# Fourteen products of the identity with 512 constant columns ahead of the attention pipeline

### Which function is being tuned?

```python
x = x + _L0_xattn_ref(_layernorm(x), ctx, ctx, mask, Wq, bq, Wk, bk, Wv, bv, Wo, bo)   # 16 heads of 8, 77 keys
x = x + _L0_ffn_ref(_layernorm(x), centroids, ln_g, ln_b, w1, b1, w2, b2)              # 8 experts, hidden 512
x = x + _L1_xattn_ref(_layernorm(x), ctx, ...)   # 3 rounds of slot attention with a GRU cell
x = x + _L1_ffn_ref(_layernorm(x), ...)          # 8 experts, hidden 512

def _L0_xattn_ref(query, key, value, mask, ...):
    Q, K, V = (_split_heads(v @ W + b) for each of query, key, value)
    scores = einsum('bhqd,bhkd->bhqk', Q, K) / sqrt(HEAD_DIM)
    scores = where(mask == 0, -1e9, scores)
    out = einsum('bhqk,bhkd->bhqd', softmax(scores), V)
    return merge_heads(out) @ Wo + bo
```

### What was edited?

TensorE's program gets fourteen products behind its waits at the end of the prologue, each with the 128x128 identity as the stationary operand and 512 columns of the constants as the moving one, float32, written to PSUM bank 3. Nothing reads what they write; the first attention step's scores overwrite it. No wait or semaphore is added.

```diff
             pe.wait_ge(ld_const, 32)
             pe.wait_ge(v_ready, NG)
             pe.wait_ge(ld_w1, 48)
+            for _ in range(14):
+                nc.tensor.matmul(bank[3][:], ident, consts[:, 0:512], start=True, stop=True)
 
             def p_turn(b, par, q):
```

### Where does the old version spend its time?

How to read it: one execution, slowest core, us unless ns; L and a number is a source line. 1 busy time by engine, 2 the same in 40 slices (tenths; PEclk the granted TensorE clock), 3 DMA queues, 4 the chain that set the end, 5 groups by cost and what they waited for, 6 DMA issues and landing times.

```text
span 572.3 us, 8350 instructions
## 1 busy us (share of the span) xinstructions
PE 429.3 (75%) x2334; PEld 336.0 (59%) x2335; DVE 294.9 (52%) x760; ACT 242.4 (42%) x566; POOL 152.0 (27%) x230
## 2 busy tenths in 40 slices
PE   4489999999999748699914887878876800799900
PEld 4268888888888622699812544546454700699900
DVE  3455454564554263254428788887888640244302
ACT  1154434444344305344514477786766210355400
POOL 4131211212211146111055032231312046111054
PEclk9855555555555559799975799999999555799965
DMA  8393000000000001400212600000000001410123
GB/s 258 85 332 141 1 1 0 0 0 0 1 2 1 0 25 50 106 21 17 56 46 68 270 1 0 1 1 0 0 0 1 0 24 50 107 37 0 56 69 92
DMA packets 27743, 27.43 MB, mean 48 GB/s; under 512 B 2288, under 2 KB 25543, under 8 KB 27207
## 3 DMA queue, kind: packets, MB, share of 16 engines
q1 hardware_dynamic: 24565, 21.85, 11.8%
q0 software_dynamic: 2048, 4.20, 2.5%
q10 hardware_dynamic: 1106, 1.09, 0.6%
HBM read 17.23 MB, written 9.18 MB: 46 GB/s over the span
## 4 chain that ended last, share of the span: by engine, by line
PE 53%; issue 21%; POOL 12%; DVE 7%; DMA 3%; ACTq 2%; ACT 1%; POOLq 0%; SPq 0%; DVEq 0%
PE psum L1106 12%; PE psum L437 9%; PE psum L426 8%; PE psum L1090 7%; POOL xs L368 5%; PE psum L1126 4%; POOL f_all L374 3%; PE psum L1162 2%; POOL sq L615 2%; POOL dd L620 2%; ACTq L642 2%; PE psum L1164 1%; PE psum L434 1%; DMA ctxT_all<-in_ctxT_all 1%; PE psum L1064 1%
## 5 line engine op out<-in xcount | busy, mean ns | idle before, releaser
L467 ACT ACTIVATE hidT<-psum,w_up 128x128 f32<-128x128 f32 x184 | 52.9, 367 | 87.7 <-PE psum L426 87.7
L1106 PEld LDWEIGHTS psum<-v_rows,pT 128*128 128x128 f32 (+1 forms) x320 | 71.4, 331 | 2.5
L1106 PE MATMUL psum<-v_rows,pT 128*128 (+4 forms) x320 | 71.9, 380 | 0.0
L437 PE MATMUL psum<-weights,hidT 128*128 x368 | 53.5, 288 | 0.0
L426 PE MATMUL psum<-xtT,w_up 128*128 128x128 f32 x368 | 52.4, 289 | 0.5 <-DVE xtT L486 0.3
L426 PEld LDWEIGHTS psum<-xtT,w_up 128*128 128x128 f32 x368 | 48.0, 204 | 1.1 <-DVE xtT L486 0.6
L437 PEld LDWEIGHTS psum<-weights,hidT 128*128 128x128 f32 x368 | 44.8, 192 | 3.1
L1090 PE MATMUL psum<-consts,probs 128*128 128x128 f32 (+1 forms) x160 | 45.4, 429 | 0.0
L660 ACT COPY pT<-psum 128x512 f32<-128x512 f32 (+1 forms) x48 | 23.1, 482 | 50.8 <-PE psum L1090 50.8
L620 POOL TENSOR_TENSOR dd<-hT,nn 128x512 f32<-128x512 f32 x12 | 21.4, 1780 | 86.0 <-ACT nn L760 86.0
L580 POOL TENSOR_TENSOR x<-wo_sb,xbo 128x128 f32<-128x128 f32 x16 | 7.3, 455 | 131.1 <-ACT wo_sb L684 131.1
(11 more groups left out here) (198 smaller groups left out, 834.5 us busy)
## 6 DMA issues: line engine op xcount, KB each, us to landing
weights<-in_wf SPq DMA_DIRECT2D x4, 2060.0 KB, 13.2
xs<-zero SPq DMA_DIRECT2D x2, 1472.0 KB, 9.6
ys<-tile_rows SPq DMA_DIRECT2D x4, 512.0 KB, 3.2
tile_rows<-xs SPq DMA_DIRECT2D x2, 960.0 KB, 6.9
tile_rows<-xs SPq DMA_DIRECT2D x2, 512.0 KB, 4.0
out<-f_all SPq DMA_DIRECT2D x4, 256.0 KB, 2.3
x_all<-in_x SPq DMA_DIRECT2D x1, 768.0 KB, 9.7
xh_all<-in_mask ACTq DMA_DIRECT2D x1, 616.0 KB, 5.2
```

The lines of the kernel that those rows point to most:

```text
L437: last = nc.tensor.matmul(y, hidT[1 - p][:, c, :], weights[:, bass.ds(e, 1), W_2 + c * D:W_2 + (c + 1) * D].rearrange("p o f -> p (o f)"), ...
L467: last = nc.scalar.activation(hidT[p][:, c, :], hidden(p, c), ACT.Silu if l else ACT.Relu, bias=w_up[q][:, W_B1 + c:W_B1 + c + 1])
L1106: last = nc.tensor.matmul(bank[6][:, h * HV:(h + count) * HV].rearrange("p (h c) -> p h c", c=HV), pT[(par + q) % 2][0:rows_c, c - lo, :], ...
```

### What were the times without the change?

| | |
|---|---|
| median of 3 runs | 568.65 us (568.07 to 573.54) |
| profiled execution, its own time | 574.09 us |
| its span | 572.3 us |
| mean granted TensorE clock | 0.735 of full speed |
| PE busy | 429.3 us (75%) |
| PEld busy (weight load) | 336.0 us (59%) |
| DVE busy | 294.9 us (52%) |
| ACT busy | 242.4 us (42%) |
| POOL busy | 152.0 us (27%) |

### What was predicted before the run?

Nothing was bound by TensorE where the change acts, but attention behind it was, at 1.2 GHz. Base 568.65 us plus 6.5 of overrun less 0.9 given back by full clock made 574.2 us, range 567 to 577.

### Did it help?

The kernel now needs 0.93% more time.

| | before | with the fourteen products |
|---|---|---|
| median of 15 runs each | 573.54 us (567.91 to 574.14) | 577.84 us (572.82 to 579.32) |
| ratio | | 1.0093, 95% interval 1.0058 to 1.0128 |
| profiled execution, its own time | 574.09 us | 579.32 us |
| its span | 572.3 us | 577.5 us |
| mean granted TensorE clock | 0.735 | 0.744 |

The change costs 0.93%, some 5.3 us (0.0093 x 573.54), within 1%; the two medians are 4.3 us apart, the two profiled executions 5.2. One thing is needed to read the medians: the runs of the kernel before lie in two groups, six from 567.9 to 569.7 us and nine from 573.5 to 574.1. The runs with the change begin 4.9 us above the lowest of before and end 5.2 us above the highest.

What follows compares the result with a forecast made beforehand.

Steps and rivals of the forecast that it cites:

- The size of the change: Whole kernel: fourteen products add 6.5 us of delay, less 0.9 us given back at the start of attention.
- 12.0 - 5.5 = 6.5 us: End of prologue: fourteen products last 12.0 us in TensorE's 5.5 us wait, so the first transposition starts 6.5 us later.
- What full clock gives back at the start of attention: First two attention products at full clock give back 0.6 us, VectorE's and ScalarE's first rows some 0.3 more.
- rows ready ahead: Start of attention: VectorE's and ScalarE's first rows, ready ahead, give back some 0.3 us.
- The time: Whole kernel: 568.65 + 6.5 - 0.9 = 574.2 us, range 567 to 577.
- The loss of the clock: Behind the first scores TensorE's 1.71 us wait grows above 2 and the clock falls; then the same steps as before.
- The other side: Attention: full clock survives the hole and holds sixteen steps, 46 us won, 522 us; faster by over 1% had 0.17.
- The length of a full-clock step: Attention's sixteen steps, 9.8 us each, would shrink to about 6.5 us if the full clock held.

### Why was the prediction right in the change and wrong in the time?

**The main cause.** The fourteen products last 12.0 us, and TensorE had only 5.5 us to spare where they stand. The overrun pushes all of the pipeline back: the first routing product behind attention starts 5.03 us later, and the kernel measures 0.93% (0.58 to 1.28) longer. That the overrun is the cost, and not the products as such, is shown by the kernel with six of them, 5.3 us that fit: its ratio to the kernel before is 1.000 (0.996 to 1.004).

**The size of the change** was forecast as 6.5 us of overrun less 0.9 given back, 5.6 us on a base of 568.65; 5.3 us were measured by the ratio, 4.3 by the medians. The mechanism of the term 12.0 - 5.5 = 6.5 us held. In the pair of traces the first transposition is 5.52 us later, less than 6.5, because the prologue's last products before the fourteen happened to start 0.82 us earlier there (16.95 against 17.77 us), and the fourteen joined them 0.17 us before their modelled end. Over six traces of this kernel and its variants that start lies between 16.95 and 18.13 us, whatever the change, so one pair of traces gives the delay to about 1 us. In the other pair, both with plain products in place of transposes, the fourteen moved the first transposition by 6.26 us. What full clock gives back at the start of attention was put at 0.6 us for the products and 0.3 us for rows ready ahead; the two traces show 0.48 us in all, so that the agreement of 5.6 with 5.3 owes something to luck: both terms were too large in this pair and their misses offset each other in part. The 0.3 us were not there: the wait for qT was 0.46 us as before, since each of these waits is for an answer to a product of TensorE itself.

**The time** was forecast as 568.65 + 6.5 - 0.9 = 574.2 us and failed at the first term of this sum, 568.65 us for the kernel before. That was the median of three runs (568.07, 568.65, 573.54), two of which came from the lower of two groups; over fifteen runs the median is 573.54 us, 4.9 us more. The measured 577.84 us lies 0.84 us above the range of 567 to 577, which was laid around a base from the lower group. The profiled execution's own 574.09 us stood in the table and said as much: 574.09 + 5.6 is 579.7, and the profiled execution with the change took 579.32. Which group the median falls in is in part a matter of the draw: nine of these fifteen runs are in the upper one, but only four of thirteen and one of seven in the two later sets of runs of the same kernel, whose medians were 569.17 and 569.18 us.

**The loss of the clock** was right. It was forecast that the hole in TensorE's work behind the first scores, 1.71 us before, grows beyond 2 us and takes the full clock away: it became 2.59 us, with the clock at 0.74 and then 0.50 from 35 us on.

**The other side**, full clock held through attention's sixteen steps for 522 us, was given little weight, on the ground of that hole and of 40 us of work at 0.50 without a pause. With that hole filled by three more products the clock lasted one more step and fell, and the kernel took 577.26 us against 569.18 before on that chip. What raised the clock was not an early start but other work: with plain products in place of the transposes of the probabilities, and no fourteen, the kernel took 540.22 us against 569.17, clock 0.88 from 80 to 160 us. The Trainium skill says so in "TensorE: Matmul & The Clock Gate", "Part 4: PE-mode transpose": a transposition is not counted as busy in the way that a product is. These runs agree with it, 0.50 with transposes and 0.88 with products, though a product is also the longer work (a group of four takes 2.08 us at 1.2 GHz, four transposes 1.12), and no run parts the two. Nor did transposes rule the full clock out: it read 1.00 for up to 6 us in steps that have them. The length of a full-clock step, 6.5 us in the forecast, was 6.86 us for the one early step measured with transposes (1.39 us of it a wait), and 7.3 to 7.6 us with the slower products.

### What carries over to other kernels?

Work that only keeps an engine warm is free as long as it ends before the wait that it fills would have ended; size it by that wait (six products, 5.3 us for a hole of 5.5), and what overruns is paid in full. Free is not useful: these six won nothing that the runs show. Before buying a warm start, look at what follows. If a long stretch is busy without a pause and still shows the low clock, its own work deserves the first try: here a start at full clock was lost in the first hole, and with that hole filled within a step or so, while other instructions for the same result raised the clock. And take the base from as many runs as can be had, with the profiled execution's own time as one more of them.

### What did the runs show of the hardware?

- TensorE busy without a pause is not enough for its clock. 80 us at 40.00 of 40.00 stayed at 0.50 with ten transposes and ten products of 18 to 27 columns with V in each step; the same step with plain products for these transposes ran at 0.88. How much the short products with V take away was not tried.
- In such work the clock comes and goes by itself: 1.00 from 36 to 39 us and 0.50 at 46 us in the kernel with six products, with no hole over 0.51 us between 36 and 47 us. Kernels in which it does so differ from run to run: 537.29 to 547.04 us with plain products, and two groups 5 us apart in the kernel before. The mean granted clock of single runs goes with these groups: of thirteen runs on one chip the four from 573.33 to 574.37 us had 0.732 to 0.735, the nine from 568.23 to 569.30 us 0.738 to 0.748. The one trace of that kernel, 574.09 us with 0.735, reads 0.50 all the way from 26 to 200 us; that with six products, 569.3 us with 0.748, has two spells of 1.00 in attention and reaches routing 4.66 us earlier. So a spell or two of full clock in attention is the likely difference of the groups; no run of the kernel before from the lower group has a trace that would show it.
- Early in the span the granted clock on record may not be the one that TensorE had. In the prologue it reads 1.00 in both traces, and yet the same 32 instructions of L1064 have a median of 417 ns in the kernel before and 292 ns in the kernel with the fourteen. Answers on line L1064, minimum, median and maximum in ns, of the kernel before and of the one with the change:

```profile
L1064 PE MATMUL psum<-w,ctxT_all x32: 272/417/495, 8.2 to 14.1; 128*77 128x128 f32 x32
```

```profile
L1064 PE MATMUL psum<-w,ctxT_all x32: 272/292/496, 8.3 to 13.3; 128*77 128x128 f32 x32
```

They end 0.8 us earlier in the second, though the change stands behind them. That the clock rose at another moment of the same work, unrecorded, is the likely reading; no row shows it.
